# Values copied straight from PSUM into the block form, and a new order of the calls on every engine

**Profile.** One profiled execution on the slowest core, in us unless ns is written; L12 is line 12 of the kernel. 1 busy time (PEld: TensorE's weight loads), 2 busy tenths in 40 slices (PEclk: granted clock), 3 DMA queues, 4 the chain that ended last, 5 costly groups with the idle time before them and its releaser, 6 DMA issues.

```text
span 83.8 us, 1646 instructions; the slowest of 8 cores (80.8 to 83.8 us)
## 1 busy us (share of the span) xinstructions
PE 75.1 (90%) x617; PEld 60.9 (73%) x617; DVE 45.4 (54%) x118; ACT 48.5 (58%) x119; POOL 30.3 (36%) x36
## 2 busy tenths in 40 slices
PE   4994979999859999998996989999999999999960
PEld 4992756667737799885865876778798878987950
DVE  1010998899998695694365080442155199454320
ACT  6027136989096969898986839880799125401000
POOL 7200200006812393797059520029706992000000
PEclk9999999999999999999999999999999999999998
DMA  2879988866249700000600687000000000000101
GB/s 31 234 154 299 320 299 254 241 237 186 98 112 264 235 8 8 0 0 0 169 11 0 209 237 293 20 0 0 0 0 0 0 0 0 0 8 0 63 0 63
DMA packets 3321, 8.48 MB, mean 101 GB/s; under 512 B 369, under 2 KB 882, under 8 KB 3314
## 3 DMA queue, kind: packets, MB, share of 16 engines
q1 hardware_dynamic: 3314, 8.38, 33.9%
HBM read 8.12 MB, written 0.26 MB: 100 GB/s over the span
## 4 chain that ended last, share of the span: by engine, by line
PE 62%; DVE 18%; DMA 7%; issue 4%; ACT 4%; SPq 1%; DVEq 0%; ACTq 0%
PE ps L935 53%; DMA gxf<-in_gxf 7%; DVE res L676 3%; PE ps L1176 3%; DVE res L595 2%; DVE qkv_lo L582 2%; DVE top L712 2%; PE ps L1266 1%; ACT masked L295 1%; PE ps L1220 1%; DVE cvblk L733 1%; DVE f L662 1%; ACT t_hi L295 1%; PE ps L1202 1%; PE ps L1130 1%
## 5 line engine op out<-in xcount | busy, mean ns | idle before, releaser
L855 POOL TENSOR_TENSOR gu_lo<-stage,gu_hi 128x1024 fp32r<-128x1024 f32 (+1 forms) x6 | 12.8, 2146 | 9.4 <-ACT gu_hi L295 9.4
L935 PE MATMUL ps<-idle 128*128 128x256 f32 x33 | 8.8, 383 | 1.2 <-DVE idle L598 1.2
L935 PE MATMUL ps<-gu_hi,t_hi 128*128 128x512 f32 (+1 forms) x24 | 9.5, 394 | 0.3 <-ACT t_hi L295 0.3
L935 PE MATMUL ps<-gu_lo,t_hi 128*128 128x512 f32 (+1 forms) x24 | 8.9, 372 | 0.0
L935 PEld LDWEIGHTS ps<-idle 128*128 128x128 f32 x33 | 6.4, 258 | 1.6 <-DVE idle L598 1.2
L712 DVE TENSOR_REDUCE top<-ps 128x8 fp32r<-128x512 f32 x8 | 5.1, 684 | 4.5 <-PE ps L935 4.5
L855 POOL TENSOR_TENSOR down_lo<-stage,down_hi 128x1024 fp32r<-128x1024 f32 (+1 forms) x3 | 6.1, 2026 | 3.4 <-ACT down_hi L295 3.4
L935 PE MATMUL ps<-qkv_hi,t_hi 128*128 128x512 f32 (+1 forms) x16 | 5.8, 363 | 1.3 <-ACT t_hi L295 1.3
L295 ACT ACTIVATE h_hi<-ps 128x256 fp32r<-128x256 f32 x6 | 2.2, 384 | 7.4 <-PE ps L935 3.7
L935 PE MATMUL ps<-gu_hi,t_lo 128*128 128x512 f32 (+1 forms) x24 | 6.0, 372 | 0.0
L935 PE MATMUL ps<-down_hi,h_hi 128*128 128x256 f32 (+1 forms) x18 | 5.8, 329 | 0.0
(11 more groups left out here) (178 smaller groups left out, 187.5 us busy)
## 6 DMA issues: line engine op xcount, KB each, us to landing
stage<-in_w_gu SPq DMA_DIRECT2D x4, 512.0 KB, 5.7
stage<-in_w_qkv SPq DMA_DIRECT2D x4, 384.0 KB, 9.1
stage<-in_w_down SPq DMA_DIRECT2D x2, 512.0 KB, 5.3
stage<-in_w_gu SPq DMA_DIRECT2D x2, 352.0 KB, 3.4
stage<-in_w_dense SPq DMA_DIRECT2D x1, 512.0 KB, 9.9
xw<-in_xw SPq DMA_DIRECT2D x1, 384.0 KB, 3.4
w_late<-in_w_late SPq DMA_DIRECT2D x1, 384.0 KB, 5.3
gxf<-in_gxf SPq DMA_DIRECT2D x1, 314.0 KB, 6.2
```

The costliest lines, as they stand in the source:

```text
L855: pool.tensor_tensor(lo, stage[0:rows, n % RING, 0:cols], f32(hi), ALU.subtract).then_inc(w_lo_r[n % RING], 1)
L935: return pe.matmul(o, lhs, rhs, start=start, stop=stop, skip_group_check=True)
```

**Timings so far.**

| | before |
|---|---|
| time, median of 3 runs | 85.73 us (85.07 to 85.74) |
| the profiled execution | 85.55 us |
| its span on the slowest core (core 7) | 83.8 us |
| spans of the 8 cores | 80.8 to 83.8 us |
| TensorE matmul busy | 75.1 us, 90% |
| TensorE weight load busy | 60.9 us, 73% |
| VectorE busy | 45.4 us, 54% |
| ScalarE busy | 48.5 us, 58% |
| GpSimd busy | 30.3 us, 36% |
| chain that ended last | PE 62%, DVE 18%, DMA 7%, issue 4%, ACT 4% |

**Task.**

```python
# first layer
memory_proj = einsum('bme,de->bmd', memory, W_mem)
attn = softmax(einsum('bnd,bmd->bnm', hidden, memory_proj) / sqrt(D))
memory_context = einsum('bnm,bmd->bnd', attn, memory_proj)
gate = sigmoid(einsum('bnf,df->bnd', concat([hidden, memory_context]), W_gate) + b_gate)
x = rmsnorm(hidden + gate * memory_context, norm_w)
# second layer
residual = x
x = rms_norm(x, ln_in_w)
mixed = where(vm, x @ v_qkv, x @ l_qkv)
q, k, v = heads of split(mixed, 3)
q, k = apply_rotary(q, k, position_ids)
ctx = sdpa(q, k, v, causal=True)
h = residual + where(vm, ctx @ v_dense, ctx @ l_dense)
ck, cv = heads of split(encoder_outputs @ ckv_w)
h = h + sdpa(heads(rms_norm(h, ln_post_cross_w) @ cq_w), ck, cv) @ cdense_w
mi = rms_norm(h, ln_post_attn_w)
h = h + where(vm, silu(mi @ v_gate) * (mi @ v_up) @ v_down, silu(mi @ l_gate) * (mi @ l_up) @ l_down)
```

**Patch.** The buffer `v_tok`, the call `values_out` and the semaphore `v_r` are gone. `fill_vblk` reads PSUM and applies the factor of the norm in each of its four copies, and `keys_t` waits for the last of them. The calls of all engines and the order of the weight loads are rearranged. Among them, VectorE turns the positions into one-hot form after the first softmax instead of ahead of it, the two weightings `weigh` stand one behind the other after `fused_l(1)`, GpSimd starts its first difference after the second `root_both`, TensorE does all of tile 1's qkv products ahead of the scores of tile 0, and the context's key and value product (`ctx_kv`) comes after `context_t(1)`. The diff is cut; the rest of it is more reordering of the same kind in the later stages.

```diff
...
-        v_tok = sb("v_tok", [P, NT, D])
...
             load_chunk(0)
-            load_chunk(3)
             load_chunk(1)
             load_chunk(2)
+            load_chunk(3)
+            load_chunk(4)
             sp.dma_start(norm0[:, :], a["norm0"]).then_inc(norm0_in, 16)
-            load_chunk(4)
             load_chunk(5)
-            load_chunk(8)
             load_chunk(7)
-            load_chunk(9)
             sp.dma_start(w_late[:, :], a["w_late"]).then_inc(late_in, 16)
             load_chunk(6)
+            load_chunk(8)
+            load_chunk(9)
...
-            def values_out(t):
+            def fill_vblk(t):
                 act.wait_ge(v_mm, t + 1)
                 act.wait_ge(rms_r[1], t + 1)
-                copy(v_tok[:, t, :], ps[:, H(t), 0:D], rms[:, 1, t:t + 1]).then_inc(v_r, 1)
-
-            def fill_vblk(t):
-                act.wait_ge(v_r, t + 1)
-                v = v_tok[:, t, :].rearrange("p (h e c) -> p h e c", h=PAIRS, e=2)
+                v = ps[:, H(t), 0:D].rearrange("p (h e c) -> p h e c", h=PAIRS, e=2)
                 for b in range(2):
+                    own = slice(64 * b, 64 * b + 64)
                     for e in range(2):
-                        last = copy(vblk[64 * e:64 * e + 64, t, b, :, e * HD:(e + 1) * HD], v[64 * b:64 * b + 64, :, e, :])
+                        last = copy(vblk[64 * e:64 * e + 64, t, b, :, e * HD:(e + 1) * HD], v[own, :, e, :],
+                                    rms[own, 1, t:t + 1])
                 last.then_inc(vb_r, 1)
...
+            exp0()
             c_tok_out(1)
-            exp0()
             gm_out()
             p0_t_out()
             am_out(0)
+            split_chunk(1)
             am_out(1)
-            mask_tables()
             gate(0)
-            split_chunk(1)
+            split_chunk(2)
             fused_v(0)
-            split_chunk(2)
             split_ft(0)
             gate(1)
+            squares_f(0)
             trig_out()
+            mask_tables()
+            fused_v(1)
             squares_g(0)
-            squares_f(0)
-            split_chunk(4)
-            fused_v(1)
-            trig_scale(0)
-            squares_g(1)
             split_ft(1)
             squares_f(1)
-            values_out(0)
+            trig_scale(0)
+            fill_vblk(0)
+            squares_g(1)
+            split_chunk(7)
             trig_scale(1)
+            split_chunk(4)
             q_out(0)
-            split_chunk(5)
-            split_chunk(7)
-            fill_vblk(0)
+            fill_vblk(1)
...
             ck_blocks()
             cq_out(0)
+            split_chunk(9)
             squares_x2(0)
-            ctx_t_out(1)
-            split_chunk(9)
-            residual(1)
+            squares_x2(1)
...
+            fixed_columns()
             idle_zeros()
-            fixed_columns()
             bias_low()
+            softmax0_and_picks()
             positions()
-            softmax0_and_picks()
             split_hi(0)
             split_lo(0)
-            split_hi(3)
-            split_lo(3)
+            split_lo(1)
             fuse(0)
             fused_l(0)
-            split_lo(1)
-            weigh(0)
+            split_hi(3)
             split_lo(2)
+            split_lo(3)
             split_ft(0)
             fuse(1)
+            fused_l(1)
+            weigh(0)
+            weigh(1)
             ones_in_blocks()
-            fused_l(1)
-            weigh(1)
+            split_ft(1)
             rotary(0, 1)
             rotary(0, 0)
             k_out(0)
...
             qkv_scales()
-            causal_mask()
+            root(0, 0)
             root_both(0)
+            root_both(1)
             split_lo(4)
-            root_both(1)
-            cross_q_weights()
-            split_lo(7)
-            root(0, 0)
-            split_lo(8)
             root(0, 1)
             split_lo(5)
+            cross_q_weights()
             root(2, 0)
+            split_lo(7)
+            root(2, 1)
             split_lo(9)
             split_lo(6)
-            root(2, 1)
-            split_lo(10)
-            split_lo(13)
             root(3, 0)
             mlp_factors(0)
+            split_lo(8)
+            split_lo(10)
+            root(3, 1)
             split_lo(12)
-            root(3, 1)
+            split_lo(11)
+            split_lo(13)
...
             def warm_keys(t):
-                pe.wait_ge(v_r, t + 1)
+                pe.wait_ge(vb_r, t + 1)
...
             def keys_t(t, idle_products=0):
-                pe.wait_ge(v_r, t + 1)
+                pe.wait_ge(vb_r, t + 1)
...
+            scores0()
             warm_start()
+            x_tok(0)
+            gate_x(0, 0)
...
             qkv_high(1, 0)
+            qkv_high(1, 1)
             keys_t(0)
+            qkv_low(1)
             queries_t(0)
-            qkv_high(1, 1)
+            qkv_values(1)
             mask(0)
             scores(0)
-            warm_gate()
-            qkv_low(1)
-            less_top(0, 0, 0)
-            less_top(0, 0, 1)
-            qkv_values(1)
-            probs_t(0, 0, 0)
-            probs_t(0, 0, 1)
             keys_t(1)
             queries_t(1)
+            mask(1)
+            less_top(0, 0, 0)
+            scores(1)
+            less_top(0, 0, 1)
+            probs_t(0, 0, 0)
+            less_top(1, 0, 0)
+            probs_t(0, 0, 1)
+            less_top(1, 0, 1)
             values(0, 0, 0)
+            probs_t(1, 0, 0)
             values(0, 0, 1)
-            mask(1)
-            scores(1)
+            probs_t(1, 0, 1)
+            values(1, 0, 0)
             context_t(0)
-            ctx_kv()
-            less_top(1, 0, 0)
-            less_top(1, 0, 1)
+            values(1, 0, 1)
             dense(0)
-            probs_t(1, 0, 0)
-            probs_t(1, 0, 1)
-            cross_input_t(0)
-            values(1, 0, 0)
-            values(1, 0, 1)
             warm_probs(1, 0)
-            cross_q(0)
             warm_probs(1, 0)
             context_t(1)
+            ctx_kv()
+            cross_input_t(0)
+            dense(1)
+            cross_q(0)
             cross_scores(0)
-            dense(1)
+            cross_input_t(1)
...
```

More of the change, by code:

```diff
@@ L236, in build_program @@
         sq_r, vsum_r, rms_r, x1_r = sems("sq_r", 4), sem("vsum_r"), sems("rms_r", 4), sem("x1_r")
-        ft_mm, ft_hi, ft_lo, qk_mm, v_mm, v_r, vb_r = (
-            sem(n) for n in "ft_mm ft_hi ft_lo qk_mm v_mm v_r vb_r".split())
+        ft_mm, ft_hi, ft_lo, qk_mm, v_mm, vb_r = (
+            sem(n) for n in "ft_mm ft_hi ft_lo qk_mm v_mm vb_r".split())
         trigs_r, rope_parts, q_rope, k_rope, qt_mm, kt_mm, qt_r, kb_r = (
@@ L270, in _ @@
             load_chunk(0)
-            load_chunk(3)
             load_chunk(1)
             load_chunk(2)
+            load_chunk(3)
+            load_chunk(4)
             sp.dma_start(norm0[:, :], a["norm0"]).then_inc(norm0_in, 16)
-            load_chunk(4)
             load_chunk(5)
-            load_chunk(8)
             load_chunk(7)
-            load_chunk(9)
             sp.dma_start(w_late[:, :], a["w_late"]).then_inc(late_in, 16)
             load_chunk(6)
+            load_chunk(8)
+            load_chunk(9)
+            load_chunk(12)
+            load_chunk(14)
             load_chunk(10)
-            load_chunk(14)
+            load_chunk(11)
             load_chunk(13)
-            load_chunk(11)
-            load_chunk(12)
             for t in range(NT):
@@ L479, in _ @@
             act.preload_act_table(ACT.Exp)
+            wmt_out()
             bias_high()
             q0_out()
-            wmt_out()
             c_tok_out(0)
+            exp0()
             c_tok_out(1)
-            exp0()
             gm_out()
@@ L488, in _ @@
             am_out(0)
+            split_chunk(1)
             am_out(1)
-            mask_tables()
             gate(0)
-            split_chunk(1)
+            split_chunk(2)
             fused_v(0)
-            split_chunk(2)
             split_ft(0)
             gate(1)
+            squares_f(0)
             trig_out()
+            mask_tables()
+            fused_v(1)
             squares_g(0)
-            squares_f(0)
-            split_chunk(4)
-            fused_v(1)
-            trig_scale(0)
-            squares_g(1)
             split_ft(1)
             squares_f(1)
-            values_out(0)
+            trig_scale(0)
+            fill_vblk(0)
+            squares_g(1)
+            split_chunk(7)
             trig_scale(1)
+            split_chunk(4)
             q_out(0)
-            split_chunk(5)
-            split_chunk(7)
-            fill_vblk(0)
+            fill_vblk(1)
+            q_out(1)
             probs(0, 0, 0)
+            residual(0)
             probs(0, 0, 1)
-            values_out(1)
             probs_t_out(0, 0, 0)
+            probs(1, 0, 0)
             probs_t_out(0, 0, 1)
[L517 to L523, removed]
             probs(1, 0, 1)
@@ L526, in _ @@
             probs_t_out(1, 0, 1)
```

(159 more changed lines are left out.)

**Effect.** The edit saved 1.4% of the run time.

| | before | after |
|---|---|---|
| time, median | 85.63 us (85.07 to 85.74, 4 runs) | 84.18 us (84.12 to 84.60, 4 runs) |
| the profiled execution | 85.55 us | 84.16 us |
| its slowest core | core 7, 83.8 us | core 0, 82.4 us |
| spans of the 8 cores | 80.8 to 83.8 us | 80.9 to 82.4 us |

The ratio is 0.986, 95% interval 0.9819 to 0.9902: the kernel became 1.4% faster. The prediction was 83.9 us.

What follows compares the result with a forecast made beforehand. The prediction took TensorE to bound the second half, with matmuls busy 26.66 of 27.00 us from 54 to 81 us, so time had to be won earlier: 85.7 - 2.5 (1.2 + 1.3) + 0.7 = 83.9 us, range 82.2 to 86.2 us.

Steps and rivals of the forecast that it cites:

- first term: Kernel start: with the one-hot work on positions after the first softmax, the chain to the gate starts about 1.2 us earlier.
- the second: Before tile 1's qkv products: its weighting no longer lies alongside GpSimd's difference, so TensorE's 1.30 us idle goes; 1.3 us won.
- The give-back: About 0.7 us lost: cross attention's key blocks lie between context product and scores; tiles in step cover fewer latencies.
- The direct copy of the values: Frees some ScalarE time, but key transposes wait for four copies instead of one; little of that expected to show.

**Why the prediction came out right, and which step of it failed.**

The prediction was 83.9 us, faster by over 1% with a chance of 0.68; measured were 84.18 us and 1.4%. It summed 1.2 us from the one-hot work moved behind the first softmax, 1.3 us from tile 1's weighting no longer held up by GpSimd, and 0.7 us given back by the tiles moving in step. The total held, its first term did not: that term was 0.8 us too large, the second 0.5 us too small, and that the total still came within 0.3 us is in part luck.

- **The main cause is the hold-up that went.** In one execution of the kernel before, VectorE's weighting of tile 1 met GpSimd's difference of 2.4 us: it took 2.63 to 2.65 us on four cores and 0.42 us on the other four, and from tile 1's transposes to the last matmul the first four took 60.07 us and the others 58.20 us: 1.87 us, on the cores that set the time. The prediction named this cause, and put 1.3 us on it, TensorE's idle time at that place. That was too little: the rotary work of tile 0 stands behind the weighting too. At tile 1's qkv products the held-up cores were 1.4 us behind the others (3.31 us from the transposes on core 7, 1.88 us on core 4), at tile 0's scores 1.8 us (6.56 and 4.74 us). With just GpSimd's difference moved behind the second norm, and the load that depends on it moved too, no core was held up, all eight took 58.2 us and the time was 84.05 us, the median of three; the kernel after took 84.54 us on the same chip.
- **The failed step: "the chain to the gate should start about 1.2 us earlier".** This was to come from VectorE's one-hot work on the positions, moved behind the first softmax. The softmax did start 1.45 us earlier, but the gate's chain gained 0.4 us. Take the slowest core of each profile; on both the constants had landed at about the same time (GpSimd's first use of them is at 8.42 and 8.43 us). From there to tile 1's transposes it took 12.29 us before and 11.91 us after. (Over all eight cores it was 12.3 to 12.6 us before and 11.5 to 12.8 us after: the gain isn't the same everywhere.) Two other things now ended last: the load of the gate's weights, whose product stands ahead of the transposed probabilities and starts 1.4 us before them (9.37 and 10.77 us), and the transposes of tile 1's x (`x_tok(1)`), moved back so far on TensorE that VectorE waited 0.61 us for them before it could finish adding x to tile 0's gated context (15.21 us). With the one-hot move alone the kernel took 85.28 us, a ratio of 0.9977 (0.9941 to 1.0012), and GpSimd's difference then held up six of eight cores, two of them one instruction earlier.
- **The give-back was there, 0.8 us instead of 0.7 us, but for the most part not as waits.** The prediction expected it from the cross attention's key blocks and from tiles that move in step and cover less of each other's latencies. After the change every core took 59.0 us from tile 1's transposes to the last matmul, 0.8 us more than the cores of before that were not held up. TensorE did wait 0.37 us for the cross attention's queries, which ScalarE copies behind the key blocks. Yet from tile 1's qkv products to the MLP, TensorE's idle time is the same, 1.5 us before (core 4, 30.25 us with 28.73 us busy) and 1.4 us after (31.09 us with 29.66 us busy). It is the busy time that grew. Three of the groups of that stretch in the list by line, of core 4 before and of core 0 after, with matmul count, busy us and mean ns:

```profile
L1176 PE MATMUL ps<-ident,sm 128*128 128x128 f32 x32 | 4.3, 275 | 0.0
L935 PE MATMUL ps<-top,minus_r 128*128 128x256 f32 x16 | 3.2, 305 | 0.2 <-DVE top L712 0.2
...
L935 PE MATMUL ps<-vblk,sm 128*64 128x34 f32 x64 | 2.3, 225 | 0.0
```

```profile
L1171 PE MATMUL ps<-ident,sm 128*128 128x128 f32 x32 | 5.1, 283 | 0.1
L930 PE MATMUL ps<-top,minus_r 128*128 128x256 f32 x16 | 3.8, 317 | 0.4 <-DVE top L707 0.4
...
L930 PE MATMUL ps<-vblk,sm 128*64 128x34 f32 x64 | 2.6, 227 | 0.0
```

  The same 32 transposes are busy for 5.1 instead of 4.3 us, because they now come in eight groups of four, each behind the other tile's call, instead of four groups of eight: a group of four takes 0.60 to 0.66 us, one of eight 1.04 to 1.20 us. The rows overlap, so the groups' sums differ by more than the 0.93 us by which the busy time grew. That each further group costs TensorE up to 0.2 us (0.8 us for four more groups) is read from these rows and was not tested by a kernel of its own, so what causes the give-back is argued and not shown.
- **The direct copy of the values decides nothing.** The prediction expected little to show. TensorE waited 0.27 us for it on tile 1; with the old copy put back into the kernel after, it took 59.06 to 59.08 us instead of 59.00 to 59.05 us from tile 1's transposes to the last matmul. The time of that kernel was 84.83 us (84.42 to 85.03), but in the two profiled executions (84.53 and 84.16 us) nearly all of the difference lies ahead of this stretch: tile 1's transposes start at 20.69 and 20.34 us.

The account closes for these two executions: between their slowest cores, 0.38 us at the start and 1.01 us behind it (60.03 to 59.02 us) make 1.4 us, the difference of their spans (83.8 and 82.4 us). The 1.01 us are 1.83 us won (60.03 to 58.20 us) less 0.82 us given back.

**What to carry to other kernels.**

Where the time is that of the slowest core, read the same row on all cores before pricing a wait: a duration with two values on eight cores that run one program can be a race between two engines, as it was here, and the cores that win it show, in the same trace, what the kernel would take without it. Then remove the race with the smallest move and follow what the moved call frees: here one difference and one load did at least what the reordering of every list did, while moving the difference alone put a load, and ScalarE behind it, late. And before a chain's start is brought forward, look for what lands next: here the load of the gate's weights took over.

**What the runs showed of the hardware that was not expected.**

- The loser of the collision between VectorE and GpSimd can't be told from the recorded starts. With the one-hot work moved, VectorE's masked copy is recorded at 19.50 us, 0.04 us ahead of GpSimd's difference, and was still the one held up for 2.53 us. In the kernel before, GpSimd's row starts 0.01 to 0.03 us ahead of VectorE's both where it won and where it lost. Only the durations tell.
- The collision also took a VectorE instruction with a single tensor input in SBUF: the masked copy (f32, 128x256, with a scalar from SBUF) took 2.53 us instead of 0.35 us. The Trainium skill, SBUF — State Buffer, section "Who interferes with whom", names `tensor_scalar` among the operations that can take the port pair shared with GpSimd; this row agrees. The rotary products, which read PSUM, took their 0.42 us beside the same difference (at 27.12 us in the kernel after, inside its 26.91 to 29.28 us).
- TensorE's granted clock does not set the two groups of cores apart: in the execution before it was 0.996 to 1.0 on all cores, with 1.0 on two of the four that were held up.
